# A four-layer sandwich kernel: attention's prologue rearranged, chunk 0's rows stacked by matmul, chunk 3's projections and the ternary weights made inside attention

### What does this kernel compute?

```
x: 2048 rows x 128, float32; 16 heads of 8; causal mask
x = x + LN(attention(LN(x)))       # Q, K, V = LN(x) @ WQ, WK, WV; softmax(QK^T / sqrt(8) + mask) V @ WO
x = x + LN(ffn(LN(x)))             # bitlinear: w_fc (512x128), w_proj (128x512) rounded to -1, 0, 1 times
                                   # the row's mean |w|; plus a gated low-rank term; relu, squared
x = x + LN(mamba(LN(x)))           # 256 channels, 16 states, depthwise convolution of 4, scan over 2048 steps
x = x + LN(linear(LN(x)))          # weight plus a low-rank product of four small matrices
```

### What does the change do?

Chunk 0's split parts no longer pass through DRAM: TensorE copies them into stacked rows with 0/1 matrices (`pick`), and ScalarE and VectorE evict them. The rows of ones beside the keys come by DMA from a small tile, where GpSimd filled two 32-partition blocks; GpSimd's order of constants is changed, and the ones beside the values are filled chunk by chunk. GpSimd makes the ternary weights, which VectorE made; their transposed products become jobs of units 1 and 2. Chunk 3's transpose and values become one job in unit 0, its queries and keys one in unit 1, and its split follows there and in unit 2. The weights are staged in another arena, and the order of the prologue on every engine changes. The core of the diff:

```diff
+        stage_q = arena_q[:, 4096:8192]
...
-        w_fc = probs[:, 0, 0, :].rearrange("p (m e) -> p m e", m=HT)
-        w_pj = probs[:, 0, 1, :]
+        w_fc = stage_q[:, 0:512].rearrange("p (m e) -> p m e", m=HT)
+        w_pj = stage_q[:, 512:1024]
...
+        PREP_AT = ((1, 1), (2, 1))
+        ROWS3_AT, PARTS3_AT, LOW3_AT = (0, 3), (1, 3), (2, 0)
...
+            def pad_keys():
+
+                sp.wait_ge(consts, PADS_SET)
+                rows = pad_rows.bitcast(BF16).rearrange("p (a t) -> p a t", a=1)
+                for par in range(2):
+                    r = HALF * par + ROWS
+                    sp.dma_start(ks[r:r + 3, :, CW:], rows.to_broadcast([3, 8, 3 * CW])).then_inc(pads, 16)
...
-            store_parts(0)
-            sp.wait_ge(parts_stored[0], 32)
-            sp.wait_ge(pads, 2)
-            stack_q(0)
+            pad_keys()
             store_parts(1)
-            stack_k(0)
             sp.wait_ge(parts_stored[1], 32)
...
+            chained(nc.gpsimd.memset(head_rows[:], 0.0), 8)
+            for g in range(4):
+                chained(nc.gpsimd.affine_select(out=head_rows[:], in_=head_rows[:], compare_op=ALU.not_equal, fill=1.0,
+                                                base=-32 * g, pattern=[[-2 * DK, 2], [-DK, 2], [-1, DK]],
+                                                channel_multiplier=1), HEAD_ROWS_SET - 3 + g)
...
+            chained(nc.gpsimd.memset(pad_rows, two_ones), PADS_SET)
...
-            nc.gpsimd.memset(arena_k[32:64, :], two_ones).then_inc(pads, 1)
-            pool.wait_ge(pads, 1)
-            nc.gpsimd.memset(arena_k[96:P, :], two_ones).then_inc(pads, 1)
...
+            for c in range(CHUNKS):
+                nc.gpsimd.memset(vaug[:, TPC * c:TPC * (c + 1), :, DK:], 1.0).then_inc(consts, 1)
...
+            def ternary(out, w, cols):
+
+                width = w.shape[1] // len(cols)
+                part = [slice(width * n, width * (n + 1)) for n in range(len(cols))]
+                over_s, under_s = tmp_w[:, 0, :], tmp_w[:, 1, :]
+                for t, k in zip(part, cols):
+                    nc.gpsimd.tensor_scalar(over_s[:, t], w[:, t], scl[:, 2, k:k + 1], None, ALU.is_gt)
+                for t, k in zip(part, cols):
+                    ins = nc.gpsimd.tensor_scalar(under_s[:, t], w[:, t], scl[:, 0, k:k + 1], None, ALU.is_lt)
+                after(ins)
+                after(nc.gpsimd.tensor_tensor(over_s, over_s, under_s, ALU.subtract))
+                after(nc.gpsimd.tensor_tensor(under_s, over_s, w, ALU.subtract))
+                after(nc.gpsimd.tensor_tensor(over_s, w, under_s, ALU.add))
+                for t, k in zip(part, cols):
+                    ins = nc.gpsimd.tensor_scalar(out[:, t], over_s[:, t], scl[:, 1, k:k + 1], None, ALU.mult)
+                ins.then_inc(ternary_done, 1)
+
+            pool.wait_ge(scales_done, 1)
+            ternary(tern_pj, w_pj, [HT])
+            pool.wait_ge(ternary_done, 1)
+            ternary(tern_fc.rearrange("p m e -> p (m e)"), w_fc.rearrange("p m e -> p (m e)"), list(range(HT)))
...
+            def stack(m):
+
+                pe.wait_ge(parts_done, m + 1)
+                if m == 0:
+                    pe.wait_ge(resid_done, 2)
+                for v in range(2):
+                    n = 2 * m + v
+                    for pair in range(2):
+                        if n:
+                            pe.wait_ge(stack_dve if pair else stack_act, n)
+                        for s in range(3):
+                            for blk in (2 * pair, 2 * pair + 1):
+                                rows = slice(32 * blk, 32 * blk + 32)
+                                ins = mm(stack_bank(blk), pick[rows, m, s, v, :], parts[rows, 0, m, s, :],
+                                         start=(s == 0), stop=(s == 2), tile_position=(32 * blk, 0))
+                        ins.then_inc(stack_ps, 1)
+
             pe.wait_ge(consts, 6)
+            first_transpose(0)
             qkv(0)
+            first_transpose(1)
+            stack(0)
             qkv(1)
+            stack(1)
...
+            pe.wait_ge(xT_done[0], CHUNKS - 1)
+            pe.wait_ge(parts_done, 2 * (CHUNKS - 1))
+            pe.wait_ge(v_taken, CHUNKS - 1)
             pe.wait_ge(prep_act, PREP_SLOTS)
-            pe.wait_ge(consts, 15)
-            pe.wait_ge(pads, 2)
+            pe.wait_ge(consts, VALUES_SET)
+            pe.wait_ge(pads, 32)
+            pe.wait_ge(stack_act, 4)
+            pe.wait_ge(stack_dve, 4)
...
+            def last_rows():
+
+                slot_free("rows", 3)
+                b = job_banks("rows", 3)
+                pe.wait_ge(xn_done[0], CHUNKS)
+                transposed_chunk(0, 3, xn, b[:, 0, :])
+                pe.wait_ge(xT_done[0], CHUNKS)
+                for i in range(TPC):
+                    ins = mm(b[:, 1, P * i:P * (i + 1)], xTc[3][:, P * i:P * (i + 1)], w_qkvo[:, 2, :],
+                             start=(i == 0), stop=(i == TPC - 1), skip_group_check=True)
+                ins.then_inc(qkv_ps, 1)
+
+            def last_parts():
+                slot_free("parts", 3)
+                b = job_banks("parts", 3)
+                for m in range(2):
+                    mm(b[:, m, :], w_qkvo[:, m, :], xTc[3], start=True, stop=True).then_inc(qkv_ps, 1)
+
+            def prepare(n):
+
+                pe.wait_ge(ternary_done, n + 1)
+                slot_free("prep", n)
+                b = job_banks("prep", n)[:, 0, :]
+                for m in range(HT):
+                    cols = slice(P * m, P * (m + 1))
+                    if n == 0:
+                        ins = mm(b[:, cols], tern_pj[:, cols], centre[:, :], start=(m == 0), stop=(m == HT - 1),
+                                 skip_group_check=True)
+                    else:
+                        mm(b[:, cols], tern_fc[:, m, :], ident[:, :], start=(m == 0), stop=False, skip_group_check=True)
+                        ins = mm(b[:, cols], q1[:, :], uT[:, cols], start=False, stop=(m == HT - 1),
+                                 skip_group_check=True)
+                ins.then_inc(prep_pe, 1)
...
+            act.wait_ge(eps_set, 2)
+            ln_rstd(0, 0)
+            act.wait_ge(consts, HEAD_ROWS_SET)
+            for m, rounds in enumerate((SPLIT_Q, SPLIT_K)):
+                for t, s in enumerate(rounds):
+                    rows = pick[:, m, s, :, :].rearrange("p v (a r) -> p v a r", a=2)
+                    f(rows[:, :, :, DK * t:DK * (t + 1)], head_rows[:, :, :, :], ACT.Copy)
+            ln_rstd(0, 1)
...
+            take_xT(0, 0, bank[0])
+            high_parts(0)
+            middle_parts(0)
+            take_values(0)
+            ln_rstd(0, 2)
+            ln_rstd(0, 3)
+            take_xT(0, 1, bank[0])
+            act.wait_ge(consts, HEAD_ROWS_SET + 4)
+            take_stack(0)
+            high_parts(1)
+            take_values(1)
+            take_stack(1)
+            middle_parts(1)
...
+                    if (u, j) == ROWS3_AT:
+                        b = job_banks("rows", 3)
+                        take_xT(0, 3, b[:, 0, :])
+                        act.wait_ge(qkv_ps, 3 * 3 + 1)
+                        f(vaug[:, TPC * 3:, :, 0:DK],
+                          b[:, 1, :].rearrange("p (i h d) -> p i h d", i=TPC, h=HEADS), ACT.Copy).then_inc(v_taken, 1)
+                    if (u, j) == PARTS3_AT:
+                        b = job_banks("parts", 3)
+                        act.wait_ge(parts_stored[1], 32)
+                        for m in range(2):
+                            act.wait_ge(qkv_ps, 3 * 3 + 2 + m)
+                            f(parts[:, 1, m, 0, :], b[:, m, :], ACT.Copy).then_inc(hi_done, 1)
+                    if (u, j) == LOW3_AT:
+                        for m in range(2):
+                            act.wait_ge(resid_done, 2 * 3 + m + 1)
+                            f(parts[:, 1, m, 1, :], resid3[:, m, :], ACT.Copy).then_inc(mid_done, 1)
...
+            first_stats(0)
             pre_norm(0, 0, 0)
+            first_stats(1)
+            first_stats(2)
             pre_norm(0, 0, 1)
             residual(0)
+            low_parts(0)
+            first_stats(3)
             pre_norm(0, 0, 2)
-            low_parts(0)
+            dve.wait_ge(consts, HEAD_ROWS_SET + 4)
+            take_stack(0)
             residual(1)
-
-
             dve.wait_ge(weights_in, 16 * N_WEIGHTS)
+            weight_scales()
+            take_stack(1)
+            low_parts(1)
...
-            ternary(tern_pj[:, :], w_pj[:, :], HT).then_inc(prep_dve, 1)
-            dve.wait_ge(prep_dve, 2)
-            for m in range(HT):
-                ins = ternary(tern_fc[:, m, :], w_fc[:, m, :], m)
-                if m < HT - 1:
-                    chained(ins)
-            ins.then_inc(prep_dve, 1)
+            residual(2)
+            low_parts(2)
             dve.wait_ge(act_step, 1)
             dve.wait_ge(prep_act, 2)
             v.tensor_scalar(neg_ag[:, :], neg_ag[:, :], -1.0, None, ALU.mult)
```

(156 more changed lines are left out.)

98 lines of the change are left out of this document (49 added, 49 removed).

### Where does the old version spend its time?

The page is one execution under the profiler, slowest core; times in us unless marked ns, Lnnn a source line. Parts: engine busy times, 40 slices in busy tenths (PEclk is TensorE's granted clock), DMA queues, the critical chain, the costliest instruction groups (busy, mean ns, idle before and its releaser), DMA issues.

```text
span 889.5 us, 16034 instructions
## 1 busy us (share of the span) xinstructions
PE 705.9 (79%) x5914; PEld 269.9 (30%) x5914; DVE 714.7 (80%) x1025; ACT 524.2 (59%) x1195; POOL 345.0 (39%) x342
## 2 busy tenths in 40 slices
PE   1777788898999898999998989974666676776675
PEld 0443333333323323332232455531111221221222
DVE  7777877898799999899974164658999999999984
ACT  2522546776778787878888746563333463463552
POOL 9301221111111013010110332000899999999992
PEclk9955879998999999999998999997677977777886
DMA  4340223200200000000000000000000000000000
GB/s 118 86 128 2 52 29 79 26 2 3 37 2 1 2 1 3 1 2 2 2 3 1 1 1 27 28 27 27 0 1 0 1 1 12 1 0 13 1 13 12
DMA packets 20899, 16.70 MB, mean 19 GB/s; under 512 B 3999, under 2 KB 19540, under 8 KB 20820
## 3 DMA queue, kind: packets, MB, share of 16 engines
q1 hardware_dynamic: 20820, 15.67, 7.6%
HBM read 11.01 MB, written 4.46 MB: 17 GB/s over the span
## 4 chain that ended last, share of the span: by engine, by line
PE 38%; DVE 33%; POOL 10%; issue 10%; ACT 7%; DMA 0%; SPq 0%; DVEq 0%; ACTq 0%; POOLq 0%
DVE maxcol L1565 18%; PE bank L796 11%; PE bank L778 6%; POOL arena_v L596 5%; PE bank L759 4%; POOL arena_v L568 4%; DVE arena_v L1807 3%; PE bank L950 3%; DVE xn L1458 2%; ACT probs L1295 2%; DVE arena_v L1654 2%; PE bank L896 2%; PE bank L765 1%; ACT bank L1377 1%; DVE arena_v L1697 1%
## 5 line engine op out<-in xcount | busy, mean ns | idle before, releaser
L1565 DVE TENSOR_REDUCE maxcol<-bank 128x2 f32<-128x1024 f32 (+3 forms) x320 | 323.2, 1060 | 52.0 <-PE bank L765 27.7
L1295 ACT ACTIVATE probs<-bank 128x512 f32<-128x512 f32 (+3 forms) x640 | 300.3, 536 | 90.0 <-PE bank L778 83.9
L553 POOL TENSOR_SCALAR_AFFINE_SELECT probs<-probs 128x256 f32<-128x256 f32 x128 | 52.0, 406 | 412.9 <-ACT probs L1295 412.7
L796 PE MATMUL bank<-probs,arena_v 128*32 128x256 f32 (+3 forms) x2560 | 192.7, 381 | 0.5 <-POOL probs L553 0.5
L950 PE MATMUL bank<-arena_k,sel 32*128 32x512 f32 x512 | 100.3, 839 | 86.2 <-DVE arena_v L1654 81.6
L1807 DVE TENSOR_TENSOR_SCAN arena_v<-bank,carry,arena_v 128x512 f32<-128x512 f32 x128 | 156.9, 1267 | 11.6 <-POOL arena_v L568 10.8
L1377 ACT ACTIVATE bank<-bank,neg_ag 128x512 f32<-128x512 f32 x128 | 79.2, 657 | 128.6 <-PE bank L950 128.6
L596 POOL TENSOR_TENSOR arena_v<-arena_v,c_rep 128x1024 f32<-128x1024 f32 x63 | 148.1, 2350 | 9.1 <-DVE arena_v L1807 4.9
L759 PE MATMUL bank<-arena_k,arena_q 48*128 48x512 bf16 (+3 forms) x640 | 124.5, 373 | 18.4 <-DVE maxcol L1565 15.1
L778 PE MATMUL bank<-arena_q,arena_k 51*128 51x512 bf16 (+3 forms) x640 | 132.7, 368 | 7.3 <-ACT probs L1295 7.2
L568 POOL TENSOR_SCALAR arena_v<-arena_v 128x1024 f32<-128x1024 f32 x64 | 66.9, 1045 | 54.9 <-DVE arena_v L1654 49.7
(11 more groups left out here) (243 smaller groups left out, 682.1 us busy)
## 6 DMA issues: line engine op xcount, KB each, us to landing
split_parts<-parts SPq DMA_DIRECT2D x8, 384.0 KB, 3.6
arena_q<-split_parts SPq DMA_DIRECT2D x48, 64.0 KB
arena_k<-split_parts SPq DMA_DIRECT2D x48, 64.0 KB
x<-in_L_attn_x SPq DMA_DIRECT2D x4, 256.0 KB, 3.1
arena_q<-maxT SPq DMA_DIRECT2D x64, 3.0 KB
parts<-bc_rows SPq DMA_DIRECT2D x4, 256.0 KB
c_rep<-bc_rows SPq DMA_DIRECT2D x4, 256.0 KB
out_x<-x SPq DMA_DIRECT2D x3, 256.0 KB, 2.3
```

Source lines behind the costliest of these rows:

```text
L796: ins = mm(pv_ps[32 * n:32 * n + 32, lo:hi], vaug[:, j, 4 * quad + n, :], probs[:, s % 3, n, lo:hi], start=(j == 0 and part == 0), stop=(j ...
L1295: f(probs[:, s_ % 3, n, q0:CW], st_bank[(4 * s_ + n) % 3][:, q0:CW], ACT.Exp, scale=DK ** -0.5).then_inc(exp_done, 1)
L1565: v.tensor_reduce(maxcol[:, w_ % 2, i, 2 * m:2 * m + 2, g], job_banks("piece", gp)[:, :, 0:w], AX.X, ALU.max).then_inc(scores_max, 1)
```

### How fast was the old version?

| | |
|---|---|
| median of 3 | 891.06 us (890.21 to 897.05) |
| profiled execution | 891.18 us, span 889.5 us |
| mean granted TensorE clock | 0.869 |
| TensorE matmul busy | 705.9 us (79%) |
| VectorE busy | 714.7 us (80%) |
| ScalarE busy | 524.2 us (59%) |
| GpSimd busy | 345.0 us (39%) |

### What was expected?

Where the change acts, the kernel was taken as bound by a serial prologue, then by TensorE and VectorE passing banks. 891 - 16 + 8 = 883 us, with some stacking overlap 882; range 872 to 893.

### Did it help?

Change in run time: -0.73%.

| kernel | median, us | lowest to highest | ratio to before, 95% interval |
|---|---|---|---|
| before (12 runs) | 895.48 | 890.21 to 901.13 | 1 |
| changed (12 runs) | 888.10 | 886.32 to 889.81 | 0.9927 [0.9904, 0.9949] |

The changed kernel is 0.7% faster, 7.4 us by the medians. The two profiled executions differ by only 1.4 us (891.2 and 889.8 us, spans 889.5 and 888.1): the kernel before was profiled at the low end of its runs, 4.3 us under its median, and the changed kernel at the high end of its own, 1.7 us over. The last experiment shows where the spread of the kernel before comes from.

A forecast was written before the change was run, and what follows sets the result against it.

The forecast's parts named there:

- 1 us for overlap: In the prologue, some overlap of the stacking may add to the gain, so 882 us was said instead of 883.
- The prologue's gain: Before attention: first score maximum expected near 45 us instead of 61.16 us, 16 us sooner.
- The reason given for chunk 0: In the prologue: long GpSimd fills slow the normalisations; normalising the first chunk before them brings it about 10 us sooner.
- The stacking: In the prologue: small matmuls replacing chunk 0's scratch round trip add 10 to 12 us of chained matmuls and evictions.
- What comes back: In attention's first units: roughly 14 us of lifted-out TensorE work, part fitting into idle time, gives 8 us back.
- The clock: In attention's first ten full microseconds the granted clock is 0.50; moved jobs run there at half clock; no separate size.
- The way to a slower kernel: Unit 1: VectorE waits stall maxima, jobs hold bank slots; 16 us or more return, 12 saved; about 895 us; slower chance 0.10.
- The base: Whole kernel: the time before the change, taken as 891 us, from which saving and price were counted.

The follow-up runs named there:

- The last experiment: The kernel before, with nothing changed, profiled in another execution: median 895.8 us, ratio 1.0004 [0.9965, 1.0044] to before.

### Why was the prediction half right?

**Main cause.** The change saves 14.3 us in the prologue (the first score maximum, where attention's own work begins on VectorE, at 46.87 instead of 61.16 us), and the work moved into attention's first three of 16 units takes 13.5 us of it back. Both sizes are shown: with all moved work left out, attention's last output was taken 13.5 us sooner than in the changed kernel (489.97 against 503.51), the median was 876.4 us against 888.1, and attention's own length, from the first maximum to the last output, was that of the kernel before (442.9 and 443.5 us, against 456.6 in the changed kernel).

**The size of the outcome: near the forecast by luck.** The forecast was 16 us saved less 8 us given back, and 1 us for overlap: 891 to 882 us. The medians differ by 7.4 us, but saving and price nearly cancel: the two profiled executions differ by only 1.4 us, 1.1 us of it at attention's end. The rest is the spread of the runs: the kernel before was profiled 4.3 us under its median, and the changed one 1.7 us over its own. The prediction had no term for that.

**The prologue's gain, forecast at 16 us: right.** It was 14.3 us. The reason given for chunk 0 was right as well: with only GpSimd's fills changed, eight normalisations took 3.99 instead of 15.30 us, and in the changed kernel TensorE's first matmul came 10.6 us sooner (6.93 instead of 17.49). Of the 14.3 us those fills account for 5.05 by themselves. The other 9.2 came with the rest together: the stacking by matmul, the new order, and ternaries and chunk 3 gone from the prologue. No run tells these apart. The stacking, estimated at 10 to 12 us, stands in the chain with 7.6 us of matmuls and evictions.

**What comes back, forecast at 8 us: the step that failed.** The prediction counted roughly 14 us of TensorE work and let almost half of it fit into TensorE's idle time, because TensorE was busy for only 7.45 of 10 us between 70 and 80 us of the kernel before. The work was sized about right: the four jobs' stretches add to 12.4 us. The overlap was wrong: 13.5 us came back, and none of the work went into idle time. From the first maximum to unit 2's output TensorE was busy for 49.3 us and idle for 14.5 with the jobs left out, and busy for 61.4 and idle for 17.3 with them. So the idle time was there and was no room. In attention TensorE and VectorE pass banks to each other; while TensorE did the low-rank product (106.83 to 112.66 us) VectorE was busy for 0.45 us. Of TensorE's idle time in these units of the kernel before, waits of 13.5 us ended with a pass of VectorE; such waits stay when more work is put between them. The two groups cost 9.4 us (weight products) and 5.7 us (chunk 3) of attention's length, each measured by leaving it out in one profile, and 13.7 us together.

**The clock: right in direction, worth less than it looked.** Two of the four TensorE jobs, the weight products, ran at a granted clock of 0.50. Moved to units 9 and 10, where the clock was 1.0 before each of them, they cost attention 4.7 instead of 9.4 us. The kernel was not faster for it (890.0 against 888.1 us, the intervals overlap): in its one profile the stretch between attention and the scan was 2.9 us longer, at a granted clock of 0.90 instead of 0.94. Why it was is open.

**The way to a slower kernel, forecast as waits for GpSimd's ternary weights: not what happened.** GpSimd had them ready by 50.3 us, and VectorE needed them only with the queries and keys of chunk 3, at 98 us. That sentence of the prediction let 16 us or more come back against 12 saved; 13.5 came back, through TensorE's own work, against 14.3.

**The base.** The prediction started from 891 us, the median of three runs. Twelve runs put the kernel before at 895.5 us, and a second profile of it shows where spread arises: with the first normalisation 0.29 us later, one normalisation missed the gap between two of GpSimd's fills and waited through the next, 6.95 us long, and the first maximum came 5.2 us later with everything behind it unchanged. The three long fills and eight normalisations were a race, and the profile from which the prediction was made shows its better outcome. This also fits that changing the fills alone took 10 us off the median (884.9 against 895.3 us), where the profiles show 5.8 us (spans 883.7 and 889.5).

**What follows for the change.** The fills alone, with nothing moved, gave 884.9 us, and the whole change 888.1. Everything else in the change brought the first maximum forward by another 9.2 us (46.87 against 56.11) and made attention 12.2 us longer (456.6 against 444.5): it costs about 3 us in sum.

The Trainium skill, in "SBUF — State Buffer", section "SBUF: two separate sides", describes the port pair that VectorE and GpSimd share as an exclusive lock, held for the whole instruction, which only some kinds of VectorE instruction take. The traces agree. Four normalisations take 1.11 us without a fill beside them; beside the fills of the kernel before they finished only when a fill had just ended, and the fourth of them once waited through 6.95 us. VectorE's statistics passes were not held: four took 0.87 us before the first long fill and 0.86 us beside it.

### What carries over to other kernels?

Idle time of an engine in a pipelined stage does not make work free that is moved there from a serial prologue. Where two engines hand banks to each other, that idle time is each one's wait for the other, and a job put between them can delay both by its full length: here 12.1 us of added work made three units 14.9 us longer beside 14.5 us of idle time. Count such a job at its full length unless a run with the job left out shows less. Before rearranging a prologue, look for one long operation of GpSimd beside short ones of VectorE that take far longer than without it (here 15.30 us for eight against 1.11 for four); removing that alone may be the better part of the gain. And when the kernel's runs spread by 10 us, profile it twice: a race between two engines shows as two different first matmuls.

### What did the runs show of the hardware that was not expected?

- GpSimd's fill of 32 partitions by 8192 floats took 6.95 us, one of 128 by 6144 took 5.22, one of 128 by 1536 about 1.4 (four in 5.62 us), and one of 3 by 768 took 0.73. That is 0.85 to 0.95 ns for each float of a partition in all four: the number of partitions hardly matters, the length does.
- 0.29 us at one instruction's start became 6.94 us at the next engine's (17.49 against 24.43 us).
- Beside long fills VectorE's normalisations were held (eight in 15.30 us, against 1.11 us for four without a fill) and its statistics passes were not (four in 0.86 us, against 0.87 without one).
- With the two weight products in units 9 and 10 the granted clock was 1.0 just before each of them and 0.50 right behind it (254.80 to 257.00 us, and 289.06 to 293.00). Whether the products brought that about is not shown.
